# Spreading columns by one transpose and VectorE shuffles in a two-layer graph network kernel on one Trainium2 chip

## The chip, the cores and the metric

The kernel runs on the 8 cores of one Trainium2 chip. Every core runs the same program on its own 4 of the 32 batch elements; the weights are loaded by every core, and the cores exchange nothing. The time is the device time in microseconds of the slowest core. In the profile the engines are PE (TensorE, matmuls), PEld (its weight loads, which overlap with PE), DVE (VectorE), ACT (ScalarE), POOL (GpSimd) and SP (which only issues DMAs here).

## What is computed

For each batch element `x` (256 rows of channels, 512 features), all in fp32:

```python
h = maximum(layernorm(x), 0)
# layer 0, attention; wm is adj (256 x 256)
q = wq @ h;  k = wk @ h                        # 512 each
scores = leaky_relu(q[None, :] + k[:, None])   # 512 x 512, slope 0.01
att = softmax(scores, axis=-1)
x = x + relu(wm @ (h @ att.T) + bm)
# layer 1, mixing over the 256 rows
h = maximum(layernorm(x), 0)
z_l = h @ W_lang.T;  z_g = h @ W_grav.T;  v = h @ W_V.T
K = mix of row-normalised relu(cosine(z_l)) * adj and exp(-dist(z_g)) * adj, diagonals zero
x = x + (K @ v) @ W_O.T
```

## The kernel before

The four batch elements of a core pass through a pipeline of six turns, `t = 0` to 5. In turn `t` the attention of element `a = t` is done, the z products, y products and distances of element `b = t - 1`, and the mixing kernel of element `k = t - 2`. Turns 1 to 3 have attention beside other work; only turns 2 and 3 have all three stages. Each engine runs one instruction list that is written out by hand, in order; engines are tied by semaphores, and there is no planner. An instruction whose semaphore is not there yet holds up everything behind it on its engine.

Every fp32 product is made of three matmuls on high and low parts: a tile is copied to its high part by ScalarE (`..._hi`), VectorE subtracts to get the low part (`..._lo`, recorded at the helper's line L241), and `product` (L246 to L248) issues the three matmuls.

The attention of one element, step by step. The queries and keys are columns: 512 nodes lie as 4 columns of 128 partitions. VectorE takes the maximum of q, ScalarE makes three exponentials (`exponentials`, L562 to L564): `att_r` from k, `att_a` and `att_c` from q, each 128 x 4. Because the slope of the leaky ReLU only switches between two exponentials, the unnormalised score is `att = max(r * att_c, att_a)`, with `r` along the free axis. So `att_r` has to become a row of 512 values that is the same on all 128 partitions: `spread` (PE) does it by four transposes, each of one column broadcast to 128 x 128, into one bank of 512 (`spread_r`). All transposes are matmuls against the identity and are recorded at one line, L1059 (`turned`). In turns 1 to 3 ScalarE copies that bank to `r_rows` (`rows_copy`, L594), and VectorE makes the four `att` tiles from it (`attention`, L893). ScalarE and VectorE split them into high and low parts (L588, L241), and VectorE adds the four tiles to `att_sum` (`attention_sum`, L902 to L906).

PE then multiplies `att_hi` with the features (`high_messages`, L1206 and L1207), in the middle of it sums `att_sum` over the partitions (`sum_attention`, L1195: four matmuls against a column of ones, which give 4 columns of 128 sums), and goes on with `high_messages` and `low_messages` (L1215). VectorE inverts the sums (`invert_sums`, L911). In the middle of the low messages PE waits for `inv_cols_made` and spreads the four columns of inverses as it did with `r`, again four transposes; ScalarE copies the bank to `inv_sum` (`inverse_rows`, L626), VectorE scales the messages with it (`scale_messages`, L876), ScalarE adds the bias and takes the ReLU (L641), VectorE adds the residual and takes the statistics for the next layernorm.

Around this lie, on PE: the z products of `b`, the transposes of the mixing kernel of `k` (`turn_kernel`), in turns 1 and 2 all z products ahead of the messages, in turn 3 the last z product behind them; after the low messages the y products (L1177, L1178), which need z's low parts, and `turn_y`, which waits for `inv_sum_made` and the scaled messages. On VectorE, in turn 2: the low part of z, layernorm statistics of the next element, the low part of the kernel, `attention`, `attention_sum`, a low part of z, `attention_low` twice, a low part of z, `add_residual` of element `k` (L768), `invert_sums`, `norm_low`, `scale_messages`. Turn 3 lacks the statistics, one low part of z (which comes behind the messages) and `norm_low`.

Of the kernel before, what the change touches and what calls it, by code (L numbers as in the profile page):

```python
# [18 lines left out]
P = 128  # L19
# [12 lines left out]
def program(nc, x, adj, adj_t, small_in, w_lang_t, w_grav_t, w_fold, out):  # L32
# [7 lines left out]
    with ExitStack() as ctx:  # L40
# [3 lines left out]
        def sem(name):  # L44
            return ctx.enter_context(nc.semaphore(name))
# [41 lines left out]
        att_r = sb("att_r", [P, DT])  # L87
        r_rows = sb("r_rows", [P, D])
        att = sb("att", [P, DT, D])
# [3 lines left out]
        att_sum = sb("att_sum", [P, D])  # L93
        inv_cols = sb("inv_cols", [P, DT])
        inv_sum = sb("inv_sum", [P, D])
# [49 lines left out]
        adj_off_made = sem("adj_off_made")  # L145
        exp_made = sem("exp_made")
        mix_made = sem("mix_made")
# [41 lines left out]
        att_summed = sem("att_summed")  # L189
        half_summed = sem("half_summed")  # L190
        sum_cols_ready = sem("sum_cols_ready")
        inv_cols_made = sem("inv_cols_made")
        inv_rows_ready = sem("inv_rows_ready")
# [262 lines left out]
        def _(act):  # L456
# [51 lines left out]
            for t in range(TURNS):  # L508
# [50 lines left out]
                def exponentials():  # L559

                    act.wait_ge(qk_off_made, a_count)
                    nc.scalar.activation(att_r[:], k_pos[:], ACT.Exp, scale=SLOPE - 1.0).then_inc(r_made, 1)  # L562
                    nc.scalar.activation(att_a[:], q_off[:], ACT.Exp)
                    nc.scalar.activation(att_c[:], q_off[:], ACT.Exp, scale=SLOPE).then_inc(slopes_made, 1)  # L564
# [53 lines left out]
                if t == 0:  # L618
                    nc.scalar.activation(gate, gate, ACT.Exp, scale=-1.0).then_inc(exp_made, 1)
                    nc.scalar.activation(sigma, sigma, ACT.Exp).then_inc(exp_made, 1)  # L620
                    weight_high(0, 0)
                    weight_high(0, 1)
# [51 lines left out]
        def _(dve):  # L674
# [68 lines left out]
            def scalars():  # L743

                dve.wait_ge(exp_made, 2)
                nc.vector.tensor_scalar(gate, gate, 1.0, None, ALU.add).then_inc(mix_made, 1)
                nc.vector.tensor_scalar(sigma, sigma, sigma, -2.0, ALU.mult, ALU.mult).then_inc(mix_made, 1)
                dve.wait_ge(mix_made, 2)
                nc.vector.reciprocal(mix[:, 0:1], gate).then_inc(mix_made, 1)
                nc.vector.reciprocal(neg_rate[:], sigma).then_inc(mix_made, 1)  # L750
                dve.wait_ge(mix_made, 4)
# [3 lines left out]
                dve.wait_ge(mix_made, 5)  # L755
                nc.vector.tensor_copy(coef[:, 2:4], mix[:, 2:4])
# [6 lines left out]
            def add_residual(k, row_tiles=range(CT)):  # L763

                for n, (ct, columns, out) in enumerate(out_parts(k)):
                    if ct in row_tiles:
                        dve.wait_ge(agg_ready[ct], out_count(k, n))
                        nc.vector.tensor_tensor(x2[:, k % 2, ct, columns], bank[:, out, columns],  # L768
                                                x2[:, k % 2, ct, columns], ALU.add).then_inc(out_made[ct], 1)

            for t in range(TURNS):
# [113 lines left out]
                def attention():  # L885

                    dve.wait_ge(slopes_made, a_count)
                    if a == 0:
                        dve.wait_ge(r_rows_ready, 1)
                    else:  # L890
                        dve.wait_ge(r_rows_copied, a)
                    for d in range(DT):
                        last = nc.vector.tensor_scalar(att[:, d, :], bank[:, r_bank(a), :] if a == 0 else r_rows[:],  # L893
                                                       att_c[:, d:d + 1], att_a[:, d:d + 1],
                                                       ALU.mult, ALU.max)
                        if d % 2:
                            last.then_inc(att_made[d // 2], 1)

                def attention_sum():

                    dve.wait_ge(att_made[1], a_count)
                    nc.vector.tensor_tensor(att_sum[:], att[:, 0, :], att[:, 1, :],  # L902
                                            ALU.add).then_inc(half_summed, 1)
                    nc.vector.tensor_tensor(pair_sum, att[:, 2, :], att[:, 3, :], ALU.add).then_inc(half_summed, 1)
                    dve.wait_ge(half_summed, 2 * a_count)
                    nc.vector.tensor_tensor(att_sum[:], att_sum[:], pair_sum, ALU.add).then_inc(att_summed, 1)  # L906

                def invert_sums():

                    dve.wait_ge(sum_cols_ready, a_count)  # L910
                    nc.vector.reciprocal(inv_cols[:], bank[:, 3, 0:DT]).then_inc(inv_cols_made, 1)  # L911

# [144 lines left out]
        def _(pe):  # L1057
            def turned(dst, src, done=None):
                last = nc.tensor.transpose(dst, src, ident[:])  # L1059
                if done is not None:  # L1060
                    last.then_inc(done, 1)

            def spread(dst, columns, done):
# [80 lines left out]
            for t in range(TURNS):  # L1144
# [46 lines left out]
                def sum_attention():  # L1191

                    pe.wait_ge(att_summed, a_count)
                    for n in range(DT):
# [194 lines left out]
                if has_a and t > 0:  # L1389
# [116 lines left out]
```

## Time and profile before

| what | us |
|---|---|
| median of 3 runs | 173.68 |
| the 3 runs | 173.44, 173.68, 177.04 |
| the profiled execution | 174.16 |
| its span on the slowest core (core 4), first to last instruction | 172.1 |
| spans of the 8 cores | 170.3 to 172.1 |
| PE busy in that span | 164.5 (96%) |
| DVE busy | 135.7 (79%) |
| ACT busy | 87.6 (51%) |
| POOL busy | 22.2 (13%) |

The profile shows one execution on its slowest core. Matmul records overlap (a matmul is drawn from its start to a modelled end), so a row's duration is longer than what it costs in a run of matmuls; the chain of work shows the share of each without the overlap. A number in brackets behind a timeline row is how long its engine had been idle, and for whom it waited.

### The profile page before, as it was taken

The numbers are of one execution on the slowest core, as the hardware profiler recorded it, in microseconds if no ns is written. First come the engines' busy times: TensorE is split into PE (matmuls) and PEld (weight loads), VectorE is DVE, ScalarE is ACT, GpSimd is POOL, SyncE is SP. The second block draws the span as 40 slices with busy tenths as digits, with TensorE's granted clock in tenths as the row PEclk, the third lists the DMA queues.
The fourth block names the chain that finished last, engine by engine and source line by source line (L and its number), as shares of the span: only waits on it lengthen the run. The fifth ranks groups of instructions, "written<-read, shape, count | busy, mean of one in ns | idle before, by whom it ended". The sixth has DMA issues, their size and how long they took to land.

```text
span 172.1 us, 2888 instructions; the slowest of 8 cores (170.3 to 172.1 us)
## 1 busy us (share of the span) xinstructions
PE 164.5 (96%) x1100; PEld 148.9 (86%) x1100; DVE 135.7 (79%) x334; ACT 87.6 (51%) x153; POOL 22.2 (13%) x40
## 2 busy tenths in 40 slices
PE   6679999999999999999999999999999999999992
PEld 6677788899988989999889889998899899997771
DVE  0589999699999997899956949969539996338982
ACT  3179828787993514467915144556063344442410
POOL 1301445160040040003000400000001300002000
PEclk9999999999999999999999999999999999999999
DMA  6797620920000030000020000000200000000024
GB/s 134 216 302 255 162 94 2 212 92 6 0 0 0 8 118 0 0 4 0 0 122 6 0 0 0 4 0 0 89 37 0 0 0 6 0 0 0 0 89 159
DMA packets 3325, 9.10 MB, mean 53 GB/s; under 512 B 496, under 2 KB 752, under 8 KB 3312
## 3 DMA queue, kind: packets, MB, share of 16 engines
q1 hardware_dynamic: 3168, 8.91, 17.1%
q8 instruction: 9, 0.15, 0.4%
q14 instruction: 4, 0.03, 0.1%
q10 hardware_dynamic: 144, 0.00, 0.0%
HBM read 6.82 MB, written 2.10 MB: 52 GB/s over the span
## 4 chain that ended last, share of the span: by engine, by line
PE 87%; DVE 4%; DMA 4%; ACT 1%; issue 1%; SPq 0%; POOL 0%; DVEq 0%
PE bank L246 16%; PE bank L248 16%; PE bank L247 16%; PE bank L1059 9%; PE bank L1206 5%; PE bank L1178 4%; PE bank L1177 4%; PE bank L1207 4%; PE bank L1215 4%; DMA inv_sum<-in_adj_t 4%; PE bank L1195 2%; PE bank L1229 1%; PE bank L1073 1%; DVE stats L678 1%; PE bank L1082 1%; PE bank L1084 1%
## 5 line engine op out<-in xcount | busy, mean ns | idle before, releaser
L246 PE MATMUL bank<-ht_hi,w_lo 128*128 128x256 f32 x120 | 34.2, 285 | 0.0
L248 PE MATMUL bank<-ht_hi,w_hi 128*128 128x256 f32 x120 | 33.7, 281 | 0.0
L247 PE MATMUL bank<-ht_lo,w_hi 128*128 128x256 f32 x120 | 33.6, 280 | 0.0
L247 PEld LDWEIGHTS bank<-ht_lo,w_hi 128*128 128x128 f32 x120 | 22.6, 189 | 0.1
L246 PEld LDWEIGHTS bank<-ht_hi,w_lo 128*128 128x128 f32 x120 | 22.6, 188 | 0.1
L248 PEld LDWEIGHTS bank<-ht_hi,w_hi 128*128 128x128 f32 x120 | 22.6, 188 | 0.0
L1178 PE MATMUL bank<-z_half,z_hi 128*128 128x256 f32 x64 | 15.5, 283 | 0.0
L1177 PE MATMUL bank<-z_hi,z_lo 128*128 128x256 f32 x64 | 15.5, 283 | 0.0
L241 DVE TENSOR_TENSOR z_lo<-bank,z_hi 128x512 fp32r<-128x512 f32 x16 | 10.9, 684 | 4.7 <-ACT z_hi L527 4.7
L246 PE MATMUL bank<-wvo_hi,ht_lo 128*128 128x512 f32 x32 | 13.6, 424 | 0.0
L387 POOL TENSOR_TENSOR rstd<-var,minus_half 128x2 f32<-128x2 f32 x7 | 5.2, 743 | 64.6 <-DVE var L992 64.3
L1206 PE MATMUL bank<-att_hi,ah_lo 128*128 128x512 f32 x32 | 13.0, 406 | 0.1
L248 PE MATMUL bank<-wvo_hi,ht_hi 128*128 128x512 f32 x32 | 12.7, 395 | 0.0
L247 PE MATMUL bank<-wvo_lo,ht_hi 128*128 128x512 f32 x32 | 12.6, 394 | 0.0
L1207 PE MATMUL bank<-att_hi,ah_hi 128*128 128x512 f32 x32 | 12.6, 393 | 0.0
L527 ACT ACTIVATE z_hi<-bank 128x512 fp32r<-128x512 f32 x16 | 9.4, 587 | 6.1 <-PE bank L248 6.1
L1177 PEld LDWEIGHTS bank<-z_hi,z_lo 128*128 128x128 f32 x64 | 12.2, 191 | 0.1
L1178 PEld LDWEIGHTS bank<-z_half,z_hi 128*128 128x128 f32 x64 | 12.3, 191 | 0.1
L497 ACT ACTIVATE u_hi<-bank 128x512 fp32r<-128x512 f32 x6 | 3.6, 599 | 14.9 <-PE bank L248 14.9
L531 ACT ACTIVATE z_half<-z_hi 128x512 fp32r<-128x512 f32 x16 | 10.1, 634 | 0.5
L876 DVE TENSOR_TENSOR msg<-bank,inv_sum 128x512 f32<-128x512 f32 x8 | 5.2, 686 | 6.3 <-ACT inv_sum L626 6.1
L588 ACT ACTIVATE att_hi<-att 128x1024 fp32r<-128x1024 f32 x8 | 8.1, 1055 | 3.4 <-DVE att L893 3.4
(186 smaller groups left out, 415.0 us busy)
## 6 DMA issues: line engine op xcount, KB each, us to landing
xs<-in_x SPq DMA_DIRECT2D x3, 512.0 KB, 6.6
y_gram<-in_w_fold SPq DMA_DIRECT2D x2, 512.0 KB, 9.4
y_gram<-in_w_lang_t SPq DMA_DIRECT2D x2, 512.0 KB, 5.1
out_x<-x SPq DMA_DIRECT2D x2, 512.0 KB, 2.7
out_x<-x SPq DMA_DIRECT2D x3, 256.0 KB, 2.8
xs<-in_x SPq DMA_DIRECT2D x2, 256.0 KB, 3.2
lang_grav<-in_w_fold SPq DMA_DIRECT2D x1, 512.0 KB, 10.5
x<-in_w_fold SPq DMA_DIRECT2D x1, 512.0 KB, 11.3
```

The lines of the kernel that those rows point to most:

```text
L241: nc.vector.tensor_tensor(lo, full, hi.bitcast(F32), ALU.subtract).then_inc(done, 1)
L246: nc.tensor.matmul(dst, lhs_lo, rhs_hi, start=(begins and n == 0), stop=False)
L247: nc.tensor.matmul(dst, lhs_hi, rhs_lo, start=False, stop=False)
L248: last = nc.tensor.matmul(dst, lhs_hi, rhs_hi, start=False, stop=(ends and n == len(pairs) - 1))
L527: nc.scalar.activation(z_hi[:, w, rows, :], bank[:, 4 + 2 * w + h, :].rearrange("p (t c) -> p t c", t=2), ACT.Copy).then_inc(z_hi_made[w][ ...
L531: nc.scalar.activation(z_half[:, w, rows, :], z_hi[:, w, rows, :].bitcast(F32), ACT.Copy, scale=0.5).then_inc(z_half_made[w][h], 1)
L588: nc.scalar.activation(att_hi[:, 2 * h:2 * h + 2, :], att[:, 2 * h:2 * h + 2, :], ACT.Copy).then_inc(att_hi_made[h], 1)
L1059: last = nc.tensor.transpose(dst, src, ident[:])
L1177: nc.tensor.matmul(dst, z_lo[:, w, e, nodes], z_hi[:, w, e, :], start=n == 0, stop=False)
L1178: last = nc.tensor.matmul(dst, z_hi[:, w, e, nodes], z_half[:, w, e, :], start=False, stop=n == DT - 1)
L1206: nc.tensor.matmul(dst, ah_lo[:, n, outs], att_hi[:, n, :], start=n == 0, stop=False)
L1207: nc.tensor.matmul(dst, ah_hi[:, n, outs], att_hi[:, n, :], start=False, stop=False)
```

## The change

Three things change; turn 0 stays as it was.

1. In turns 2 and 3, ScalarE writes the exponential of k not as 128 x 4 but 32 times over, as a 128 x 128 tile `wide_r`. One transpose of that tile puts column n of `att_r`, as a row of 128, on each partition p with p mod 4 = n. VectorE then fills `r_rows` by four shuffles out of that bank: shuffle n copies partition n of each group of 32 to all 32 partitions of the group and writes 128 columns. ScalarE's `rows_copy` is gone in these turns.
2. In the same turns the inverse sums are spread in the same way: VectorE copies the four columns 32 times over to `wide_cols`, PE transposes that once, VectorE shuffles four times into `inv_sum`; ScalarE's `inverse_rows` is gone.
3. In turns 1 to 3 PE no longer sums `att_sum` by matmuls against ones. It transposes its four 128 x 128 blocks into one bank, and VectorE sums along the free axis (`reduce_sum`, 4 x 128 values to 4) before the reciprocal.

Two semaphores are merged into others with shifted counts; that adds or removes no instruction. The core of the diff:

```diff
                 def exponentials():
...
+                    if a < 2:
+                        nc.scalar.activation(att_r[:], k_pos[:], ACT.Exp, scale=SLOPE - 1.0).then_inc(r_made, 1)
+                    else:
+                        nc.scalar.activation(wide_r[:, :].rearrange("p (g n) -> p g n", n=DT),
+                                             k_pos[:].unsqueeze(1).to_broadcast([P, P // DT, DT]), ACT.Exp,
+                                             scale=SLOPE - 1.0).then_inc(r_made, 1)
...
-                if has_a and t > 1:
-                    rows_copy()
...
-                    inverse_rows()
+                    if t < 2:
+                        inverse_rows()
...
+            def shuffle_rows(dst, rows, made):
+
+                for n in range(4):
+                    last = nc.vector.stream_shuffle(dst[:, n * P:(n + 1) * P], rows, [n] * 32)
+                last.then_inc(made, 1)
...
                 def attention():
...
+                    elif a > 1:
+                        dve.wait_ge(r_rows_ready, a_count)
+                        shuffle_rows(r_rows, bank[:, r_bank(a), 0:P], r_rows_copied)
...
                 def invert_sums():
...
+                        dve.wait_ge(sum_cols_ready, a_count)
+                        nc.vector.reduce_sum(sum_cols[:], bank[:, 3, :].rearrange("p (n m) -> p n m", n=DT),
+                                             AX_X).then_inc(sum_cols_made, 1)
...
+                    nc.vector.reciprocal(inv_cols[:], sum_cols[:]).then_inc(sum_cols_made, 1)
+                    dve.wait_ge(sum_cols_made, 2 * a - 1)
+                    nc.vector.tensor_copy(wide, inv_cols[:].unsqueeze(1).to_broadcast([P, P // DT, DT])).then_inc(
+                        inv_cols_made, 1)
...
+                    if t > 1:
+                        dve.wait_ge(inv_rows_ready, a_count)
+                        shuffle_rows(inv_sum, bank[:, 3, 0:P], inv_sum_made)
                     dve.wait_ge(inv_sum_made, a_count)
                     for ct in range(CT):
                         scale_messages(ct)
...
                 def sum_attention():
...
+                    if a > 0:
+                        for n in range(DT):
+                            turned(bank[:, 3, n * P:(n + 1) * P], att_sum[:, n * P:(n + 1) * P],
+                                   sum_cols_ready if n == DT - 1 else None)
+                        return
...
-                    spread(bank[:, r_bank(a), :], att_r, r_rows_ready)
+                    if a < 2:
+                        spread(bank[:, r_bank(a), :], att_r, r_rows_ready)
+                    else:
+                        turned_rows(bank[:, r_bank(a), 0:P], wide_r, r_rows_ready)
...
                     pe.wait_ge(inv_cols_made, a_count)
-                    spread(bank[:, 3, :], inv_cols, inv_rows_ready)
+                    if a < 2:
+                        spread(bank[:, 3, :], inv_cols, inv_rows_ready)
+                    else:
+                        turned_rows(bank[:, 3, 0:P], wide_cols, inv_rows_ready)
```

`turned_rows` is one call of `turned`, a single transpose.

How the instructions stand on VectorE in turn 2, from the low part of the mixing kernel (`kt_lo`) to the scaled messages (`msg`), before (the residual `x` of element k is its L768):

```order
L241 TENSOR_TENSOR kt_lo<-bank,kt_hi 128x2x2x128
L893 TENSOR_SCALAR att<-r_rows,att_c,att_a 128x512 x4
L902 TENSOR_TENSOR att_sum<-att 128x512
L904 TENSOR_TENSOR inv_sum<-att 128x512
L906 TENSOR_TENSOR att_sum<-att_sum,inv_sum 128x512
L241 TENSOR_TENSOR z_lo<-bank,z_hi 128x512
L241 TENSOR_TENSOR att_lo<-att,att_hi 128x1024 x2
L241 TENSOR_TENSOR z_lo<-bank,z_hi 128x512
L768 TENSOR_TENSOR x<-bank,x 128x512 x2
L911 RECIPROCAL inv_cols<-bank 128x4
L241 TENSOR_TENSOR h_lo<-normed,h_hi 128x512 x2
L876 TENSOR_TENSOR msg<-bank,inv_sum 128x512 x2
```

and after, in the changed kernel's line numbers:

```order
L244 TENSOR_TENSOR kt_lo<-bank,kt_hi 128x2x2x128
L781 STREAM_SHUFFLE r_rows<-bank 128x128 x4
L909 TENSOR_SCALAR att<-r_rows,att_c,att_a 128x512 x4
...
L775 TENSOR_TENSOR x<-bank,x 128x512 x2
L930 TENSOR_REDUCE sum_cols<-bank 128x4
L937 RECIPROCAL inv_cols<-sum_cols 128x4
L939 COPY wide_cols<-inv_cols 128x128
L244 TENSOR_TENSOR h_lo<-normed,h_hi 128x512 x2
L781 STREAM_SHUFFLE inv_sum<-bank 128x128 x4
L889 TENSOR_TENSOR msg<-bank,inv_sum 128x512 x2
```

Four shuffles now stand ahead of `att`, a reduction ahead of the reciprocal, a copy behind it, and four shuffles ahead of the messages. In turn 3 it is the same without `h_lo` and without the second `z_lo`; in turn 1 only the reduction is new.

On PE in turn 2, from the end of the first half of the high messages to the low messages, before:

```order
L1207 MATMUL bank<-att_hi,ah_hi 128x512
L1195 MATMUL bank<-ones_col,att_sum 128x1 x4
L1206 MATMUL bank<-att_hi,ah_lo 128x512
...
L1215 MATMUL bank<-att_lo,ah_hi 128x512 x4
L1059 MATMUL bank<-ident,inv_cols 128x128 x4
L1215 MATMUL bank<-att_lo,ah_hi 128x512 x4
```

and after:

```order
L1248 MATMUL bank<-att_hi,ah_hi 128x512
L1091 MATMUL bank<-ident,att_sum 128x128 x4
L1247 MATMUL bank<-att_hi,ah_lo 128x512
...
L1256 MATMUL bank<-att_lo,ah_hi 128x512 x4
L1091 MATMUL bank<-ident,wide_cols 128x128
L1256 MATMUL bank<-att_lo,ah_hi 128x512 x4
```

The places are the same; four matmuls against ones become four transposes, and four transposes of inverses become one.

## Rows read from the trace of the kernel before

**Rows 1.** Busy us of each engine by stretch, turns 2 and 3, then PEclk, DMA.

```profile
66.00:102.00 36.00, 36.00 (x252) 33.20 (x250) 30.20 (x76) 17.81 (x32) 3.29 (x7) 1.00 0.04 16
102.00:138.00 36.00, 36.00 (x258) 33.47 (x257) 28.56 (x72) 16.50 (x30) 2.00 (x3) 1.00 0.04 15
```

**Rows 2.** Chain that ended last, turn 2: start us, us, what.

```profile
72.38 0.11 PE bank L1059
...
86.50 0.79 PE bank L1195 x8
87.28 0.34 PE bank L1206
87.62 0.23 PE bank L1207
...
90.16 0.44 PE bank L1059 x4
```

**Rows 3.** Timeline of PE, turns 1, 2, 3: start us, us, instruction.

```profile
53.53 0.60 PE L1059 MATMUL bank<-ident,inv_cols 128*128 128x128 f32 x4
...
89.99 0.60 PE L1059 MATMUL bank<-ident,inv_cols 128*128 128x128 f32 x4
...
125.01 0.60 PE L1059 MATMUL bank<-ident,inv_cols 128*128 128x128 f32 x4
...
130.19 0.28 PE L1177 MATMUL bank<-z_hi,z_lo 128*128 128x256 f32 x1
```

**Rows 4.** Timeline of DVE, turn 2, attention to inverses.

```profile
78.47 1.91 DVE L893 TENSOR_SCALAR att<-r_rows,att_c,att_a 128x512 f32<-128x512 f32 x4
...
81.03 0.69 DVE L904 TENSOR_TENSOR inv_sum<-att 128x512 f32<-128x512 f32 x1
81.75 0.69 DVE L906 TENSOR_TENSOR att_sum<-att_sum,inv_sum 128x512 f32<-128x512 f32 x1
...
85.83 1.28 DVE L768 TENSOR_TENSOR x<-bank,x 128x512 f32<-128x512 f32 x2
87.32 0.18 DVE L911 RECIPROCAL inv_cols<-bank 128x4 f32<-128x4 f32 x1 [0.22 <-PE bank L1195]
```

**Rows 5.** Timeline of DVE, the reciprocals of turns 1 and 3.

```profile
52.64 0.17 DVE L911 RECIPROCAL inv_cols<-bank 128x4 f32<-128x4 f32 x1
...
122.88 0.17 DVE L911 RECIPROCAL inv_cols<-bank 128x4 f32<-128x4 f32 x1
```

**Rows 6.** Groups by line and shape: count, busy us, mean ns, idle before.

```profile
L241 DVE TENSOR_TENSOR z_lo<-bank,z_hi 128x512 fp32r<-128x512 f32 x16 | 10.9, 684 | 4.7 <-ACT z_hi L527 4.7
...
L808 DVE SCALAR_TENSOR_TENSOR lang_grav<-y_gram,ident 128x128 f32<-128x128 f32 x16 | 4.0, 289 | 0.3
...
L850 DVE TENSOR_REDUCE q_max<-bank 128x1 f32<-128x128 f32 x4 | 1.2, 289 | 0.6 <-PE bank L1059 0.5
...
L609 ACT ACTIVATE kt_hi<-bank 128x256 fp32r<-128x256 f32 x2 | 0.8, 386 | 2.7 <-PE bank L248 1.5 <-PE bank L1059 1.2
...
L911 DVE RECIPROCAL inv_cols<-bank 128x4 f32<-128x4 f32 x4 | 0.7, 178 | 0.2 <-PE bank L1195 0.2
```

**Rows 7.** Timeline of DVE, turn 3, messages and the last low part of z.

```profile
126.28 1.29 DVE L876 TENSOR_TENSOR msg<-bank,inv_sum 128x512 f32<-128x512 f32 x2 [3.22 <-ACT inv_sum L626]
128.85 0.69 DVE L241 TENSOR_TENSOR z_lo<-bank,z_hi 128x512 fp32r<-128x512 f32 x1 [1.29 <-ACT z_hi L527]
```

**Rows 8.** Timelines of DVE, PEld and PE: handovers between VectorE and TensorE.

```profile
13.32 0.16 DVE L835 TENSOR_REDUCE q_part<-qk 128x1 f32<-128x4 f32 x1
...
13.54 0.13 PEld L1059 LDWEIGHTS bank<-ident,q_part 128*128 128x128 f32 x1 [0.24 <-DVE q_part L835]
...
13.56 0.30 PE L1059 MATMUL bank<-ident,q_part 128*128 128x128 f32 x1
...
72.22 0.27 PE L1059 MATMUL bank<-ident,q_part 128*128 128x128 f32 x1
...
72.52 0.29 DVE L850 TENSOR_REDUCE q_max<-bank 128x1 f32<-128x128 f32 x1 [0.25 <-PE bank L1059]
```

More of the change, by code:

```diff
@@ L88, in program @@
         r_rows = sb("r_rows", [P, D])
+        wide_r = sb("wide_r", [P, P])
+        wide_cols = sb("wide_cols", [P, P])
+        wide = wide_cols[:, :].rearrange("p (g n) -> p g n", n=DT)
         att = sb("att", [P, DT, D])
@@ L93, in program @@
         att_sum = sb("att_sum", [P, D])
+        sum_cols = sb("sum_cols", [P, DT])
         inv_cols = sb("inv_cols", [P, DT])
@@ L189, in program @@
         att_summed = sem("att_summed")
-        half_summed = sem("half_summed")
         sum_cols_ready = sem("sum_cols_ready")
+        sum_cols_made = sem("sum_cols_made")
         inv_cols_made = sem("inv_cols_made")
@@ L618, in _ @@
                 if t == 0:
-                    nc.scalar.activation(gate, gate, ACT.Exp, scale=-1.0).then_inc(exp_made, 1)
-                    nc.scalar.activation(sigma, sigma, ACT.Exp).then_inc(exp_made, 1)
+                    nc.scalar.activation(gate, gate, ACT.Exp, scale=-1.0).then_inc(mix_made, 1)
+                    nc.scalar.activation(sigma, sigma, ACT.Exp).then_inc(mix_made, 1)
                     weight_high(0, 0)
@@ L743, in scalars @@
             def scalars():
-                dve.wait_ge(exp_made, 2)
+                dve.wait_ge(mix_made, 2)
                 nc.vector.tensor_scalar(gate, gate, 1.0, None, ALU.add).then_inc(mix_made, 1)
                 nc.vector.tensor_scalar(sigma, sigma, sigma, -2.0, ALU.mult, ALU.mult).then_inc(mix_made, 1)
-                dve.wait_ge(mix_made, 2)
+                dve.wait_ge(mix_made, 4)
                 nc.vector.reciprocal(mix[:, 0:1], gate).then_inc(mix_made, 1)
                 nc.vector.reciprocal(neg_rate[:], sigma).then_inc(mix_made, 1)
-                dve.wait_ge(mix_made, 4)
+                dve.wait_ge(mix_made, 6)
                 nc.vector.tensor_copy(mix[:, 1:2], mix[:, 0:1])
@@ L754, in scalars @@
                 nc.vector.tensor_scalar(mix[:, 3:4], mix[:, 0:1], -1.0, 1.0, ALU.mult, ALU.add).then_inc(mix_made, 1)
-                dve.wait_ge(mix_made, 5)
+                dve.wait_ge(mix_made, 7)
                 nc.vector.tensor_copy(coef[:, 2:4], mix[:, 2:4])
@@ L902, in attention_sum @@
                     nc.vector.tensor_tensor(att_sum[:], att[:, 0, :], att[:, 1, :],
-                                            ALU.add).then_inc(half_summed, 1)
-                    nc.vector.tensor_tensor(pair_sum, att[:, 2, :], att[:, 3, :], ALU.add).then_inc(half_summed, 1)
-                    dve.wait_ge(half_summed, 2 * a_count)
+                                            ALU.add).then_inc(att_summed, 1)
+                    nc.vector.tensor_tensor(pair_sum, att[:, 2, :], att[:, 3, :], ALU.add).then_inc(att_summed, 1)
+                    dve.wait_ge(att_summed, 3 * a + 2)
                     nc.vector.tensor_tensor(att_sum[:], att_sum[:], pair_sum, ALU.add).then_inc(att_summed, 1)
                 def invert_sums():
-                    dve.wait_ge(sum_cols_ready, a_count)
-                    nc.vector.reciprocal(inv_cols[:], bank[:, 3, 0:DT]).then_inc(inv_cols_made, 1)
+                    if a == 0:
+                        dve.wait_ge(sum_cols_ready, 1)
+                    else:
+                        dve.wait_ge(sum_cols_ready, a_count)
+                        nc.vector.reduce_sum(sum_cols[:], bank[:, 3, :].rearrange("p (n m) -> p n m", n=DT),
+                                             AX_X).then_inc(sum_cols_made, 1)
+                        dve.wait_ge(sum_cols_made, max(a, 2 * a - 2))
+                    if a < 2:
+                        nc.vector.reciprocal(inv_cols[:], bank[:, 3, 0:DT] if a == 0 else sum_cols[:]).then_inc(
+                            inv_cols_made, 1)
[3 more added lines that the diff above has]
+                    nc.vector.tensor_copy(wide, inv_cols[:].unsqueeze(1).to_broadcast([P, P // DT, DT])).then_inc(
+                        inv_cols_made, 1)
                 def mixed_low(b, ct):
@@ L1061, in turned, with turned_rows @@
                     last.then_inc(done, 1)
+            def turned_rows(dst, columns, done):
+                turned(dst, columns[:], done)
             def spread(dst, columns, done):
@@ L1191, in sum_attention @@
                 def sum_attention():
-                    pe.wait_ge(att_summed, a_count)
+                    pe.wait_ge(att_summed, 3 * a_count)
+                    if a > 0:
+                        for n in range(DT):
+                            turned(bank[:, 3, n * P:(n + 1) * P], att_sum[:, n * P:(n + 1) * P],
+                                   sum_cols_ready if n == DT - 1 else None)
+                        return
                     for n in range(DT):
@@ L1404, in _ @@
                     pe.wait_ge(inv_cols_made, a_count)
-                    spread(bank[:, 3, :], inv_cols, inv_rows_ready)
+                    if a < 2:
+                        spread(bank[:, 3, :], inv_cols, inv_rows_ready)
+                    else:
+                        turned_rows(bank[:, 3, 0:P], wide_cols, inv_rows_ready)
                     low_messages(1, 0)
```

3 lines of the change are left out of this document (removed).

## The prediction

> **What bounds the kernel now.** I read the busy time by stretch first. In the two stretches that cover turns 2 and 3, TensorE is busy for all 36.00 of 36.00 us at granted clock 1.00 (the upper of its two levels, 2.4 GHz), while VectorE is busy for 30.20 and 28.56 of them [rows 1]. So the time is the sum of TensorE's queue: what leaves this queue is gained at full price, and what makes it stand still is paid at full price. The second view is the chain that ended last, around the attention sums of turn 2: it gives what each small group of TensorE instructions really costs, since consecutive ones overlap [rows 2]. The third is the timeline: when TensorE comes to the transposes of the inverse sums in turns 1, 2 and 3 (53.53, 89.99 and 125.01 us) [rows 3], and when VectorE has made those inverses [rows 4, 5]. The reader is to see that VectorE runs without a gap from the attention tile of turn 2 at 78.47 us to the residual that ends at 85.83 + 1.28 = 87.11 us, so whatever is put into that run comes out at its end undiminished.
>
> **The change part by part.** TensorE loses work. Four sum matmuls cost 0.79 us in the chain, and the matmul behind them takes 0.34 where its next neighbour takes 0.23; four transposes cost 0.44, one costs 0.11 [rows 2]. Sums as transposes thus save 0.79 + 0.34 - 0.23 - 0.44 = 0.46 us in each of turns 1, 2 and 3. One transpose in place of four saves 0.44 - 0.11 = 0.33, for r and for the inverses, in turns 2 and 3. Together 3 x 0.46 + 4 x 0.33 = 2.70 us, if TensorE waits for nothing new.
>
> VectorE gets work, on the way to those inverses. Let S be the time from the first of four shuffles until what waits for them can start. The trace has no shuffle. The nearest row is the maximum over 128x128 values from the same kind of bank, 0.289 us [rows 6]. Lower bound: overlapped like ordinary neighbours (two residuals of some 0.684 us each take 1.28, so 0.09 overlaps [rows 4, 6]), 3 x 0.20 + 0.29 + 0.04 = 0.93; the 0.04 is a wait on its own engine (81.03 + 0.69 = 81.72, next start 81.75 [rows 4]). Upper bound: each shuffle also sets its lane pattern by an instruction priced as the small reciprocal, 0.178, with nothing overlapped [rows 6]: 4 x (0.289 + 0.178) + 0.04 = 1.91. I take four of the nearest row end to end, 4 x 0.289 + 0.04 = 1.20. Something can overlap, and a pattern has to be set; the two errors go opposite ways.
>
> The Trainium skill speaks against a cheap shuffle: "VectorE: DVE Perf Modes", section on the perf-mode tier table, gives STREAM_SHUFFLE about 2400 ns at 2048 elements and one mode only, and "Vector Engine (DVE) Microarchitecture Reference", section 3.8, has the lane mask written by an instruction of its own. An estimate from the first page, at its 0.96 GHz (2400 - 2048/0.96 = 267 ns fixed, + 133 ns for 128), is 0.40 us a shuffle and S = 1.64, by which the sum below would be a loss of 0.76 us; no row here shows a shuffle.
>
> The new inverse chain on VectorE: the summing of 4 x 128 values out of a 512-wide bank row, as the 128x512 row, 0.69; the reciprocal 0.18; each handed on with 0.04 [rows 6, 4]. From VectorE to TensorE it takes 0.08 to 0.12, taken as 0.10: q_part ends at 13.32 + 0.16 = 13.48, the weight load that waited for it starts at 13.54 and its matmul is drawn at 13.56 [rows 8]. In turns 2 and 3 the wide copy comes on top, 128x128 in SBUF, 0.29 by its nearest row [rows 6]; between a 0.18 us small operation and this, I take the dearer.
>
> Turn 1. Before, the reciprocal starts at 52.64, as soon as VectorE is free [rows 5]. Now the inverses reach TensorE at 52.64 + 0.69 + 0.04 + 0.18 + 0.10 = 53.65. TensorE is there at 53.53 - 0.46 = 53.07 and stands still for 0.58. Net -0.12: the sums' gain is given back at once.
>
> Turn 2. VectorE would be free for the inverses at 87.11 - 0.09 = 87.02; before it even idled 0.22 us for the sums [rows 4]. With S in front of the attention tile it is free at 88.22, and TensorE gets the wide inverses 0.69 + 0.04 + 0.18 + 0.04 + 0.29 + 0.10 = 1.34 later, at 89.56. TensorE is there at 89.99 - 0.46 - 0.33 = 89.20 (sums and r saved): 0.36 of waiting. The turn saves 0.46 + 0.33 + 0.33 = 1.12, net 0.76.
>
> Turn 3. The reciprocal started at 122.88, right behind the residual, 2.13 us ahead of TensorE, where turn 2 had 89.99 - 87.02 = 2.97 [rows 5, 3]. Now 122.88 + 1.20 + 1.34 = 125.42 against TensorE's 125.01 - 0.79 = 124.22: it waits 1.20. Net 1.12 - 1.20 = -0.08. Behind the waiting transpose lie the low messages, the last z product and the y products, in order. VectorE then shuffles the inverses. A single transpose is drawn 0.27 long and its reader starts 0.03 behind it (72.22 + 0.27, then 72.52) [rows 8], so the shuffles end at 125.42 + 0.27 + 0.03 + 1.20 = 126.92, where before the messages started at 126.28 [rows 7]; 0.64 later come the messages, ScalarE's ReLU and z copy behind them and the z low part, which now ends at 128.85 + 0.69 + 0.64 = 130.18, with the handover 130.28 [rows 7]. TensorE is at the y product that needs it at 130.19 + 0.08 = 130.27 [rows 3]. At this price it just fits; from S = 1.20 up it is one more wait, microsecond for microsecond.
>
> Costed at nothing: the two copies that ScalarE loses in each of turns 2 and 3 (it is not what TensorE waits for; its ReLU and z copies follow VectorE), and its wider exponential, at most the 0.386 us of a 128x256 operation [rows 6], covered by VectorE, which is still at the low feature parts when the z copy behind it is done; without that cover it would cost up to 0.39 per turn. Turn 1's later VectorE (0.73) is absorbed where VectorE later waits for TensorE's mixed nodes. In turn 2 the shuffled inverses come some tenths later than the copied ones, but turning y, which needs the messages scaled by them, stands behind all the y products.
>
> Sum: 0.76 - 0.12 - 0.08 = 0.56 us less. In general it is 2.96 - 2 S, less another S - 1.20 above 1.20. The profiled execution takes 174.16 us (span 172.1 and 2.06 around it), so 173.60; it lies 0.48 above the median of the runs, 173.68, which becomes 173.1.
>
> **The rivals.**
> A: no new wait at all, TensorE's full 2.70 us are kept, 171.0. For it: VectorE idles up to 3.22 us further on, at the messages [rows 7]. Against it: that idle time lies behind the inverses, not ahead of them, and in turn 1 there are no shuffles to be cheap; even at S = 0.93 the sum is 2.96 - 1.86 = 1.10, or 172.6.
> B, the other side: the shuffles are dear. One mechanism: four of them with their patterns stand ahead of the attention tile in turns 2 and 3 and again ahead of the scaled messages in turn 3, and each hundredth of S above 1.20 is lost three times. It decides from 2.96 + 1.20 = 3 S, S = 1.39 (0.34 us a shuffle); at the upper bound 1.91 the sum is 2.96 - 3.82 - 0.71 = -1.57, or 175.3. For it: a changing lane pattern may keep neighbours from overlapping. Against it: the nearest row, 0.289.
> C: the change doesn't make the sums cheaper, because transposes behind a switch of operands cost what the matmuls did. Then 0.46 is missing in each turn, but turns 1 and 3 wait for VectorE anyway, so only turn 2 loses about 0.10: 173.2.
>
> **How the numbers follow.** The forecast (S between 0.93 and 1.39, VectorE late in all three turns; 0.56 us gained, its own range 172.6 to 173.7) has a chance of 0.56, B of 0.34, A and C of 0.05 each. A range for 8 in 10 starts at 172.2 (the cheap bound, 172.6, less a reduction or wide copy 0.1 to 0.2 cheaper in two turns) and runs into B to 174.9, S = 1.78. About 2%, here 3.5 us, is what a measurement of this kernel can tell from no change. The whole of A, 2.70 us, is less than that, and so is the worst of B; I leave 0.03 on either side for what no row shows. So the likely result is no change that 2% would show, a little on the fast side.
>
> **What would show it right or wrong.** In the new profile: the four sum transposes at 0.44 in the chain and single transposes at 0.11; TensorE idle before the transposes of the inverses, most in turn 3 (about 1.2 us), about 0.6 in turn 1 and less in turn 2, released by VectorE's reciprocal or wide copy. The shuffles' own rows decide between the forecast and B: below 0.34 us each, the kernel is faster. The forecast is wrong in its reasoning if TensorE shows no idle time there, if the waiting sits at the high messages instead, or if turn 2 is where most is lost.

## The result and the profile after

| what | us |
|---|---|
| kernel before, median of 4 runs (range) | 174.19 (173.44 to 177.04) |
| changed kernel, median of 4 runs (range) | 171.74 (171.22 to 171.92) |
| ratio, with its 95% interval | 0.9868 (0.9838 to 0.9897) |
| profiled execution of the changed kernel | 171.60 |
| its span on the slowest core (core 4) | 169.5 |
| PE, DVE, ACT busy in that span | 161.1, 141.7, 85.5 |

The kernel became 1.3% faster, some 2.3 us by the ratio, where 0.6 was forecast. The time lies below the range, which began at 172.2. One run of before, 177.04, is a slow one that the ratio leaves out.

Busy time by stretch, which answers to [rows 1] (same columns: span, PE, PEld, DVE, ACT, POOL, PEclk, DMA):

```profile
33.00:66.00 33.00, 32.29 (x232) 29.77 (x232) 31.23 (x72) 21.35 (x38) 6.49 (x9) 1.00 0.14 38
66.00:102.00 36.00, 35.95 (x252) 32.98 (x251) 33.63 (x96) 17.96 (x32) 3.27 (x7) 1.00 0.04 16
102.00:138.00 36.00, 35.19 (x251) 32.33 (x250) 32.09 (x92) 14.97 (x27) 2.00 (x3) 1.00 0.04 16
```

The stretch of turn 1 in the kernel before, which [rows 1] does not have:

```profile
33.00:66.00 33.00, 32.92 (x234) 30.57 (x234) 30.58 (x70) 21.23 (x39) 6.49 (x9) 1.00 0.16 39
```

TensorE, nearly without a gap before, now stands still for 0.71 us in the stretch of turn 1 and 0.81 in that of turn 3; VectorE is 3.4 to 3.5 us busier in the stretches of turns 2 and 3. The chain that ended last shows where, around the inverses of turns 1, 2 and 3:

```profile
51.80 0.60 DVE z_lo L244
52.41 0.61 DVE sum_cols L930
53.01 0.02 issue
53.04 0.19 DVE inv_cols L934
53.23 0.04 issue
53.27 0.65 PE bank L1091 x4
...
86.48 1.20 DVE x L775 x2
87.68 0.61 DVE sum_cols L930
88.28 0.02 issue
88.31 0.19 DVE inv_cols L937
88.50 0.02 issue
88.52 0.24 DVE wide_cols L939
88.76 0.04 issue
88.80 0.33 PE bank L1091
...
122.29 0.61 DVE sum_cols L930
...
123.42 0.33 PE bank L1091
```

Before, this chain ran through TensorE alone here [rows 2]. Now it comes over VectorE: residual, reduction, reciprocal, wide copy, and only then the transpose. The timeline of PE gives the standstill as idle time in brackets (turn 2 has none on this core), to be held against [rows 3]:

```profile
53.27 0.65 PE L1091 MATMUL bank<-ident,inv_cols 128*128 128x128 f32 x4 [0.71 <-DVE inv_cols L934]
88.80 0.33 PE L1091 MATMUL bank<-ident,wide_cols 128*128 128x128 f32 x1
123.42 0.33 PE L1091 MATMUL bank<-ident,wide_cols 128*128 128x128 f32 x1 [0.81 <-DVE wide_cols L939]
```

The operation that the trace of before did not have, on VectorE's timeline of turn 2:

```profile
78.07 0.01 DVE L781 LOAD_MASK_SELECT r_rows<-bank  x1
78.07 0.30 DVE L781 STREAM_SHUFFLE r_rows<-bank 128x128 f32<-128x128 f32 x1
...
78.28 0.30 DVE L781 STREAM_SHUFFLE r_rows<-bank 128x128 f32<-128x128 f32 x1
...
78.70 0.30 DVE L781 STREAM_SHUFFLE r_rows<-bank 128x128 f32<-128x128 f32 x1
79.04 1.92 DVE L909 TENSOR_SCALAR att<-r_rows,att_c,att_a 128x512 f32<-128x512 f32 x4
```

A shuffle is drawn 0.30 us long but starts 0.21 after the one before it; setting its lane pattern takes 0.01. S, from the first shuffle to the attention tile, is 79.04 - 78.07 = 0.97 us.

So far everything is as the prediction had it, only somewhat cheaper. What it did not have shows where the code did not change at all. In the z products of turn 1 (three matmuls of 256 columns each, over and over), two rows that are 48 matmuls apart, on core 0 of the kernel before:

```profile
40.44 0.28 PE L246 MATMUL bank<-ht_hi,w_lo 128*128 128x256 f32 x1
...
46.13 0.28 PE L246 MATMUL bank<-ht_hi,w_lo 128*128 128x256 f32 x1
```

and the same two of the changed kernel:

```profile
40.58 0.28 PE L249 MATMUL bank<-ht_hi,w_lo 128*128 128x256 f32 x1
...
46.02 0.28 PE L249 MATMUL bank<-ht_hi,w_lo 128*128 128x256 f32 x1
```

5.69 us and 5.44 us, or a matmul every 118.5 ns and every 113.3 ns, with the granted clock at 1.00 in both. A core issues 4 elements x 2 products x 4 blocks x 4 depths x 3 = 384 of these matmuls; 5.2 ns each would be 2.0 us.

### The profile page after: what moved, and what is told of

It reads as the page before. It is cut to its first block, busy times and chain, and to the rows that moved or that the text cites. A ratio compares the mean times of both kernels' runs of the same rounds, so it can differ in the third digit from the quotient of the medians.

```text
span 169.5 us, 2873 instructions; the slowest of 8 cores (167.7 to 169.5 us)
## 1 busy us (share of the span) xinstructions
PE 161.1 (95%) x1076; PEld 144.4 (85%) x1076; DVE 141.7 (84%) x371; ACT 85.5 (50%) x149; POOL 22.3 (13%) x40
## 4 chain that ended last, share of the span: by engine, by line
PE 55%; DVE 31%; DMA 6%; issue 2%; ACT 2%; SPq 1%; POOL 0%; DVEq 0%
PE bank L249 10%; PE bank L251 10%; PE bank L250 10%; PE bank L1091 8%; DMA y_gram<-in_w_fold 6%; PE bank L1214 5%; PE bank L1213 5%; DVE att_lo L244 4%; DVE z_lo L244 3%; DVE att L909 3%; PE bank L1256 2%; DVE stats L685 2%; DVE x L775 2%; PE bank L1247 1%; DVE att_sum L922 1%
## 5 line engine op out<-in xcount | busy, mean ns | idle before, releaser
L390 POOL TENSOR_TENSOR rstd<-var,minus_half 128x2 f32<-128x2 f32 x7 | 5.8, 822 | 64.0 <-DVE var L1024 63.7
L648 ACT ACTIVATE msg<-msg,small 128x512 f32<-128x512 f32 x8 | 5.4, 716 | 14.3 <-DVE msg L889 14.3
```

## The experiments

I compared each kernel with the one before by the start times of the same matmuls on PE. The table gives by how much later (+) or earlier TensorE comes to a place, counted from the z product behind the transposes of r in turn 1, at 40.82 us before (so that the start of a run, which scatters by up to 3.6 us, drops out), as the median of cores 0 to 3 against core 4 of before (in the profiles of e5 to e8, e12 and e13 the mean granted clock of cores 4 to 7 was 0.97 to 0.995, so cores 0 to 3 are the ones to compare). "Inverses" is the first transpose of the inverse sums in turn 1; turn 2 and turn 3 are the same place there.

| kernel | sums, turn 1 | inverses, turn 1 | turn 2 | turn 3 | last matmuls |
|---|---|---|---|---|---|
| changed | -0.30 | +0.07 | -0.83 | -1.23 | -1.98 |
| e1 tiles only | -0.30 | -0.31 | -0.71 | -1.04 | -1.56 |
| e2 tiles last | +0.01 | +0.07 | -0.63 | -0.83 | -1.07 |
| e3 sums by matmul | -0.30 | -0.30 | -1.03 | -2.01 | -2.79 |
| e4 inverses first | -0.30 | -0.52 | -1.22 | -2.30 | -2.65 |
| e7 no waits | -0.30 | -0.52 | -1.63 | -3.05 | -3.77 |

**Is it the change or the place of its tiles?** The change declares three new SBUF tiles, two of 512 bytes a partition and one of 16, in the midst of the others. Tiles lie one behind the other in the order of their declaration, so all that is declared later moves. Theory: that speeds the z products up. Rival: the changed instructions do.

e1, the kernel before with the tiles and nothing else:

```diff
+        wide_r = sb("wide_r", [P, P])
+        wide_cols = sb("wide_cols", [P, P])
         att = sb("att", [P, DT, D])
...
         att_sum = sb("att_sum", [P, D])
+        sum_cols = sb("sum_cols", [P, DT])
```

> The kernel before with nothing but the three new tiles (wide_r, wide_cols, sum_cols) allocated at the places where the change puts them, unused; no instruction differs. Theory 1 (placement): the new tiles push all tiles behind them, among them the high and low node tiles that the z products read, to other addresses, and that alone shortens the z matmuls; expected a z matmul every 113 to 115 ns instead of 117 to 119, and 0.7 to 1.2 us less than before (ratio 0.993 to 0.996). Rival (the gain comes from the moved work alone): same as before, ratio 0.998 to 1.002, z matmuls at 117 to 119 ns.

Measured: 173.34 us against 174.10 on the same chip, ratio 0.9948 (0.9912 to 0.9984); the z products every 113.3 ns, TensorE 1.56 us sooner at its end. The two rows of above in e1, core 0:

```profile
40.21 0.28 PE L249 MATMUL bank<-ht_hi,w_lo 128*128 128x256 f32 x1
...
45.65 0.28 PE L249 MATMUL bank<-ht_hi,w_lo 128*128 128x256 f32 x1
```

The time shows less of it than TensorE does: by the median of the runs counted, the span of the median core fell from 171.2 to 169.7 us, that of the slowest core only from 172.0 to 171.3; in 6 of these 10 runs the slowest core was one with a mean granted clock of 0.99.

e2, the changed kernel with these three tiles declared behind all others:

```diff
-        wide_r = sb("wide_r", [P, P])
-        wide_cols = sb("wide_cols", [P, P])
...
-        sum_cols = sb("sum_cols", [P, DT])
...
         kt_lo = sb("kt_lo", [P, CT, C], F32R)
+        wide_r = sb("wide_r", [P, P])
+        wide_cols = sb("wide_cols", [P, P])
...
+        sum_cols = sb("sum_cols", [P, DT])
```

> The changed kernel with the three new tiles allocated behind all others, so that every old tile lies where it lay before. Theory 1 (placement): the part of the gain outside the changed places is lost, ratio to before 0.990 to 0.994 (1.0 to 1.7 us less than before), z matmuls back at 117 to 119 ns. Rival: as the changed kernel, ratio 0.985 to 0.989, z matmuls at 113 to 115 ns.

Measured: 173.31, ratio 0.9936 (0.9906 to 0.9967); z products every 118.5 ns, as before:

```profile
41.05 0.28 PE L249 MATMUL bank<-ht_hi,w_lo 128*128 128x256 f32 x1
...
46.74 0.28 PE L249 MATMUL bank<-ht_hi,w_lo 128*128 128x256 f32 x1
```

TensorE's start times step by more than 0.06 us at the changed places only. So three tiles that nobody uses give some 0.9 us (0.3 to 1.5 by the interval), the change without their place some 1.1 (0.6 to 1.6). The rows of PE in e2, turns 1 to 3, core 0:

```profile
53.03 0.65 PE L1091 MATMUL bank<-ident,inv_cols 128*128 128x128 f32 x4 [0.36 <-DVE inv_cols L934]
...
88.80 0.33 PE L1091 MATMUL bank<-ident,wide_cols 128*128 128x128 f32 x1
...
123.63 0.33 PE L1091 MATMUL bank<-ident,wide_cols 128*128 128x128 f32 x1 [0.69 <-DVE wide_cols L939]
```

**Are the waits for VectorE real, and what removes them?** e3 leaves the sums to the old matmuls against ones, without the reduction:

```diff
...
                 def sum_attention():
...
-                    if a > 0:
-                        for n in range(DT):
-                            turned(bank[:, 3, n * P:(n + 1) * P], att_sum[:, n * P:(n + 1) * P],
-                                   sum_cols_ready if n == DT - 1 else None)
-                        return
```

> The changed kernel with the attention sums again by four matmuls against ones in turns 1 to 3, and the reciprocal straight from the bank; the one-transpose spreads and the shuffles stay. Theory (VectorE's chain to the inverses sets when TensorE goes on): the sums by transposes save 0.46 us of TensorE per turn and cost a reduction of 0.69 us on VectorE's chain, so taking them back gains 0.1 in turn 1, loses 0.2 in turn 2 and gains 0.5 in turn 3: 0.3 to 0.5 us faster than the changed kernel, ratio to before 0.983 to 0.986. Rival (TensorE's queue alone counts): 3 x 0.46 = 1.4 us slower than the changed kernel, ratio 0.994 to 0.996.

Measured: 171.81 against 174.10, ratio 0.9855 (0.9812 to 0.9899). The waits are gone, PE on core 0:

```profile
51.85 0.60 PE L1084 MATMUL bank<-ident,inv_cols 128*128 128x128 f32 x4
...
87.59 0.27 PE L1084 MATMUL bank<-ident,wide_cols 128*128 128x128 f32 x1
...
121.63 0.27 PE L1084 MATMUL bank<-ident,wide_cols 128*128 128x128 f32 x1
```

TensorE ends 0.8 us sooner than in the changed kernel, so on its queue the third part of the change costs more in waits than it saves. By the time of the runs the two, 0.9855 and 0.9868, can't be told apart.

e4 keeps the change and puts `invert_sums` right behind the second `attention_low`, ahead of z's low part (turns 1, 2) and of the residual:

```diff
+                if has_a and t > 0:
+                    invert_sums()
...
-                if has_a and t > 0:
-                    invert_sums()
```

> The changed kernel with VectorE's summing, reciprocal and wide copy moved ahead of the low part of z and of the residual of element k, right behind the attention's low parts, in turns 1 to 3. Theory: the waits of TensorE for the inverses (some 0.8, 0.2 and 1.0 us in turns 1, 2, 3 in the changed kernel) go, and nothing else comes late: 1.6 to 2.0 us less than the changed kernel, ratio to before 0.975 to 0.978. Rival (the wait only moves: the low part of z or the residual that are now later hold up the y products): ratio 0.985 to 0.989, with TensorE idle before the y products.

Measured: 171.27, ratio 0.9837 (0.9796 to 0.9879), outside what the theory gave. The waits for the inverses are gone but for some 0.25 us in turn 1; others came. On core 0, PE and then ACT in turn 1, PE in turn 3:

```profile
58.78 0.63 PE L1091 MATMUL bank<-ident,y_gram 128*128 128x128 f32 x4 [0.25 <-ACT y_gram L547]
...
127.98 0.36 PE L1213 MATMUL bank<-z_hi,z_lo 128*128 128x256 f32 x1 [0.18 <-DVE z_lo L244]
```

```profile
56.82 1.34 ACT L648 ACTIVATE msg<-msg,small 128x512 f32<-128x512 f32 x2 [2.40 <-DVE msg L889]
58.06 1.10 ACT L547 ACTIVATE y_gram<-bank 128x512 f32<-128x512 f32 x2
```

ScalarE waits for the scaled messages, then makes its ReLU, and only then the copy of y that TensorE is to turn; turning y came 0.41 us later in turn 1 and 0.31 in turn 2, and the last y product in turn 3 0.41, for z's low part. Of the 2.03 us of waits in the changed kernel (their sum is in the next section) some 0.25 stayed, 1.13 moved and 0.67 were gained: TensorE ends 2.65 us sooner than before instead of 1.98.

e7 takes these away as well: in turns 1 and 2 `norm_low` goes behind the scaled messages, and in turn 3 the high part of z ahead of the ReLU on ScalarE:

```diff
+                if t == LAST_A:
+                    z_high(1, 0)
...
-                if t == LAST_A:
-                    z_high(1, 0)
...
-                elif has_n:
-                    norm_low(n)
...
                         scale_messages(ct)
...
+                        if has_n and t > 0:
+                            norm_low(n)
```

> The kernel with the inverses first (the run before this set, in which TensorE's wait moved from the inverses to the turning of y in turns 1 and 2, 0.4 and 0.3 us, and to the last y product in turn 3, 0.4 us), with two more moves: VectorE's norm_low behind the scaled messages in turns 1 and 2, and ScalarE's copy of the last z ahead of the messages' ReLU in turn 3. Theory (the new waits are the message chain VectorE scale, ScalarE ReLU, ScalarE copy of y, in order): they go, TensorE keeps all of its 2.7 us and the 1.6 us of the placement; 0.9 to 1.2 us less than with the inverses first, ratio to before 0.973 to 0.978. Rival (something else of VectorE, now later, holds TensorE): ratio 0.980 to 0.986.

e8 is the changed kernel again, on the same chip:

> The changed kernel once more, for a comparison on the same chip: ratio to before 0.984 to 0.990.

Measured: e7 171.35 against 174.38, ratio 0.9822 (0.9792 to 0.9852); e8 172.46, 0.9888 (0.9863 to 0.9912). e7 is 1.1 us faster than the changed kernel; from e4, timed on another chip, its ratio can't be told apart. In it the turning of y and the last y product start without a wait, some 0.27 us of waiting is left at the inverses of turn 1, and on cores 0 to 3 TensorE ends 3.77 us sooner than before, nearly both gains (1.56 us from the places and 2.57 of saved work). On core 0:

```profile
57.52 0.60 PE L1091 MATMUL bank<-ident,y_gram 128*128 128x128 f32 x4
...
92.47 0.60 PE L1091 MATMUL bank<-ident,y_gram 128*128 128x128 f32 x4
```

The time does not show this: 0.9822 misses the 0.973 to 0.978 of the theory and lies in the rival's range, though on cores 0 to 3 VectorE holds TensorE for no more than these 0.27 us. The time is that of cores 4 to 7, where in the profiled execution TensorE ends only 2.56 us sooner. Busy time in the stretch of turn 3 on core 4, e7 and then e8 (same columns as above):

```profile
102.00:138.00 36.00, 36.00 (x256) 33.47 (x255) 32.71 (x94) 15.06 (x28) 2.00 (x3) 0.98 0.04 16
```

```profile
102.00:138.00 36.00, 35.19 (x251) 32.34 (x250) 32.00 (x91) 15.14 (x28) 2.00 (x3) 1.00 0.04 16
```

With its waits gone, TensorE on that core was busy for all of the stretch and was granted 0.98 of its upper clock (2.4 GHz), where e8, with a wait in it, was granted 1.00; on core 0 both had 1.00. Whether the one has to do with the other was not tried and stays open.

**Which place decides?** Seven kernels that are the kernel before plus unused tiles; only places differ. e5 has the 16 bytes alone, e6 the two tiles of 512 bytes alone:

```diff
+        sum_cols = sb("sum_cols", [P, DT])
         inv_cols = sb("inv_cols", [P, DT])
```

> The kernel before with only the 16-byte tile sum_cols added at its place, unused: the tiles behind att_sum, the node tiles among them, move by a few bytes, not by a multiple of 512. Placement theory, first form (a shift that is not a multiple of 512 bytes is what counts): z matmuls every 113 to 115 ns and some 1.5 us off TensorE's queue between turn 1 and the end, as with all three tiles. Second form (the 1,024 bytes of the wide tiles count): as before, 117 to 119 ns.

```diff
+        wide_r = sb("wide_r", [P, P])
+        wide_cols = sb("wide_cols", [P, P])
         att = sb("att", [P, DT, D])
```

> The kernel before with only the two 512-byte tiles wide_r and wide_cols added at their place, unused: everything behind them moves by 1,024 bytes. First form of the placement theory: as before, a z matmul every 117 to 119 ns. Second form: 113 to 115 ns and 1.5 us off TensorE's queue.

e9 to e11 put an unused tile `room` at three places; e9 16 bytes between `ht_lo` and `z_hi`, e10 36 bytes ahead of `ht_hi`, e11 4 bytes ahead of `ht_hi`:

```diff
         ht_lo = sb("ht_lo", [P, 2, DT, C], F32R)
+        room = sb("room", [P, 4])
         z_hi = sb("z_hi", [P, 2, DT, C], F32R)
```

> The kernel before with one unused tile of 128 x 4 values (16 bytes of each partition) between ht_lo and z_hi: the z tiles and all behind them are moved by 16 bytes, the features ht_hi and ht_lo stay. Theory (it is the place of ht_hi and ht_lo, which the z products and the v products stream): the z products start every 118 to 119 ns as before, and TensorE's last work ends within 0.2 us of before. Rival (it is the place of what lies behind, or the total): they start every 115 ns or less and TensorE ends 1 us or more sooner.

```diff
+        room = sb("room", [P, 9])
         ht_hi = sb("ht_hi", [P, 2, DT, C], F32R)
```

> The kernel before with one unused tile of 36 bytes of each partition right ahead of ht_hi, which then begins at a multiple of 64 bytes (127,936; before at 127,900, in the changed kernel at 128,940 = 44 behind a multiple of 64). Theory (it is the place of ht_hi and ht_lo within a line of 32 or 64 bytes): the z products start at most every 115 ns, perhaps less (256 columns at 2.4 GHz are 106.7 ns), and TensorE ends at least 1.5 us sooner than before. Rival (16 bytes happened to suit, no rule of alignment): anything from 113 to 119 ns.

```diff
+        room = sb("room", [P, 1])
         ht_hi = sb("ht_hi", [P, 2, DT, C], F32R)
```

> The same with an unused tile of 4 bytes: ht_hi begins at 127,904, a multiple of 32 but not of 64. Theory of lines of 32 bytes: the same pitch of the z products as with the multiple of 64. Theory of lines of 64 bytes: a pitch between that one and the 118.6 ns of before, or that of before. Rival (a shift of this small size does nothing): 118 to 119 ns.

These left open whether the features' own place decides or their place against the weights. e12 moves the weights by 32 bytes and the features by 64, e13 (without `room2`) both by 32:

```diff
+        room = sb("room", [P, 8])
         w_hi = sb("w_hi", [P, 2, DT, D], F32R)
...
         wvo_lo = sb("wvo_lo", [P, DT, D], F32R)
+        room2 = sb("room2", [P, 8])
```

> The kernel before with two unused tiles of 32 bytes of each partition, one ahead of w_hi and one behind wvo_lo: the four weight tiles move by 32 bytes, and everything behind them, the features ht_hi and ht_lo among it, by 64. So the features keep their place within 64 bytes (28), and the weights change theirs (from 40 to 8). Theory R (what decides is how the features stand to the weights within 64 bytes: the z products were slow with the features in the one half and the weights in the other, quick with both in the same): the z products start every 115 ns or less and TensorE ends 1.5 us sooner. Theory H (the half in which the features stand decides alone): 118 to 119 ns, TensorE's end within 0.2 us of before.

> The same with the first of the two tiles alone: the weights and the features both move by 32 bytes (weights from 40 to 8, features from 28 to 60). Theory R: both have changed halves, so they stand to each other as before: 118 to 119 ns. Theory H: the features now stand in the upper half: 115 ns or less, TensorE ends 1.5 us sooner. The two kernels together tell the theories apart in both directions; if both are quick or both slow, neither theory holds.

Places are the bytes behind a multiple of 64, counted from the declarations; the pace is that of the 48 z matmuls of turn 1 on core 0, and the last column TensorE's end on cores 0 to 3, as above.

| kernel | weights | features | ns a matmul | end, us |
|---|---|---|---|---|
| before | 40 | 28 | 118.5 | |
| e6, + 1,024 bytes | 40 | 28 | 117.3 | 0.00 |
| e9, later tiles + 16 | 40 | 28 | 117.3 | +0.04 |
| e10, features + 36 | 40 | 0 | 118.3 | -0.01 |
| e13, both + 32 | 8 | 60 | 117.5 | -0.07 |
| changed | 40 | 44 | 113.3 | -1.98 (all parts) |
| e5, + 16 bytes | 40 | 44 | 113.3 | -1.57 |
| e11, features + 4 | 40 | 32 | 113.3 | -1.58 |
| e12, weights + 32, features + 64 | 8 | 28 | 113.3 | -1.53 |

The pair that decides, e12 and e13, core 0 (line numbers move with the added lines):

```profile
40.56 0.28 PE L248 MATMUL bank<-ht_hi,w_lo 128*128 128x256 f32 x1
...
46.00 0.28 PE L248 MATMUL bank<-ht_hi,w_lo 128*128 128x256 f32 x1
```

```profile
41.00 0.28 PE L247 MATMUL bank<-ht_hi,w_lo 128*128 128x256 f32 x1
...
46.64 0.28 PE L247 MATMUL bank<-ht_hi,w_lo 128*128 128x256 f32 x1
```

5.44 and 5.64 us. With the features unmoved (28) the products are quick once the weights come into the same half of 64 bytes, and with both moved they are as slow as before. In all nine kernels the pace is 113.3 where the first bytes of both operands lie in the same half, and 117.3 to 118.5 where they lie in different ones. The other cores agree: 113.3 on all eight of every quick kernel, 117.3 to 118.7 on all eight of every slow one. Steps of 117.3 and 118.6 both occur among the cores of one kernel, so what lies between these two is not a matter of place. The rule is a description of six pairs of places; others could be found that fit them too. My theory of a line of 32 or 64 bytes, on record for e10, fell: a multiple of 64 was slow. That the features' own half decides fell with e12 and e13. The times of the profiled runs of these kernels scatter more than the effect (173.18 for e5, 174.69 for e6, 173.57, 173.14, 172.19, 173.15 and 174.89 for e9 to e13), so the verdict rests on the traces; of this set only e1, with the places of e5, was timed in rounds.

## Why the prediction was wrong, by its own steps

**What bounds the kernel.** Right: TensorE's queue, as long as nothing it waits for is late. The waits sit where they were said to, at the transposes of the inverses, most in turn 3, released by VectorE's reciprocal and wide copy.

**What TensorE loses.** Right: 2.70 us said; the steps in its start times are 0.46, 0.46 and 0.44 for the sums, 0.33 twice for r, 0.28 and 0.27 for the inverses, 2.57 in all. Rival C (sums not cheaper) falls with them.

**S.** Mis-sized: 1.20 taken, 0.97 measured, next to the lower bound 0.93. The nearest row was right in length (0.289 against 0.30 drawn), but neighbours overlap to 0.21 and the lane pattern costs 0.01. So rival B falls. The estimate of 1.64 from the Trainium skill, "VectorE: DVE Perf Modes", section on the perf-mode tier table, falls too: 0.40 us a shuffle worked out from its figures, 0.21 to 0.30 here. That the lane mask is set by an instruction of its own (the Trainium skill, "Vector Engine (DVE) Microarchitecture Reference", section 3.8) the trace confirms, at a price of 0.01.

**From the residual to the transpose.** Mis-sized: 1.34 us said, 88.80 - 87.68 = 1.12 measured, through the reduction (0.61 instead of 0.69), the wide copy (0.24 for 0.29), the handover to TensorE (0.04 for 0.10) and the two on VectorE (0.02 each for 0.04). In turn 1, 53.27 - 52.41 = 0.86 for 1.01.

**The waits.** With these sizes the prediction's own steps give 0.58 - 0.15 = 0.43, 0.36 - 0.23 - 0.22 < 0, and 1.20 - 0.23 - 0.22 = 0.75 us, and its sum 2.70 - 0.43 - 0.75 = 1.52. In e2, the change with all other places as before, the waits were 0.52, 0.02 and 0.85, and TensorE gained 1.07. So the mechanism of that part holds and its size does not: 0.56 said, 1.07 found on TensorE, 0.6 to 1.6 by the interval of the times. S and the shorter chain would have made the gain larger still; waits larger by 0.21, savings smaller by 0.13 and small steps elsewhere took the rest of the 0.45 back. In turn 3 the second wait that S above 1.20 would have brought did not come. By itself it would have come out at 173.68 x 0.9936 = 172.6, inside the range.

**The step that failed** is the sum: "the time is the sum of TensorE's queue: what leaves this queue is gained at full price" was summed over the edited instructions alone, and the matmuls that nobody edited were taken to cost what they did before. The diff's three tile declarations were not looked at as a part of the change. By moving the features from 28 to 44 behind a multiple of 64 they made TensorE 1.56 us quicker. Neither a rival nor the range had a term for it, so the fast end of the range lay too high.

**How the two parts add.** On TensorE -1.56 (e1) and -1.07 (e2) make -2.63; the changed kernel shows -1.98. The missing 0.65 is in the waits: TensorE comes to the inverses sooner, VectorE does not, and the waits grow from 0.52 + 0.02 + 0.85 = 1.39 to 0.83 + 0.23 + 0.97 = 2.03, by 0.64. (These are the steps in the start times; the idle times in brackets in the rows are 0.1 to 0.2 smaller, as they count from the modelled end of the matmul before.) In the times: 0.52% (e1) and 0.64% (e2) against 1.12% (e8) and 1.32% (first comparison), all with intervals of about 0.3% on either side. Rival A, no waits at all, is not what happened; e7 comes near it on TensorE, but with its instructions in another order and with the gain of the tiles' places in it.

## What to carry to other kernels

A new SBUF tile is an edit of every tile declared behind it: before you sum up a change, list which operands move and by how much, and after it, look first at the pace of matmuls that were not changed. To judge a change alone, declare its tiles behind all the others; to judge its tiles alone, declare them without using them. When TensorE gets quicker, what it waits for does not, so gains of two parts add up only as far as the engine behind the next wait has room, and moving that wait's producer forward pays only if what it passes is not needed next.

## What the runs showed of the hardware that was not expected

The pace of matmuls of 256 columns with 32-bit operands depended on where the two operands lie in SBUF against each other: every 113.3 ns with both in the same half of 64 bytes, every 117.3 to 118.7 ns otherwise, at granted clock 1.00 (the level of 2.4 GHz) on core 0 of each kernel. The Trainium skill, "SBUF — State Buffer", section on operand start alignment, lets an operand start at any multiple of its element size, and says that this is about legality, not speed; here it has a speed, some 1.6 us of 174. The lines of 16 bytes of the Trainium skill (the same page, section on the specifications) would not tell 28 from 44, which both lie 12 behind a multiple of 16. The mean over all turns and all eight cores says the same less sharply: 118.1 ns before, 114.8 in the changed kernel (starts less than 0.14 us apart). The v products (512 columns, with the same features as the other operand) also gained, from 233.1 to 229.6 ns (starts less than 0.3 us apart), 0.3 us for their 96 matmuls. It is no general rule yet: the y products, whose two operands both lie at 28 before and both at 44 after, start every 120 ns in either. Why the halves matter was not tried and stays open.

A shuffle of 128 x 128 values out of a PSUM bank starts every 0.21 us, its lane pattern included.
